# A planned instruction order: one pool of eight product banks, and longer gathers and loads in the plan

## The edit

Before, each kind of product had banks of its own, used in turn: two for p, three for q, two for v, one for mm. Now a product of any kind takes the free bank that the plan expects to be free earliest, with at most 3, 4, 2 and 1 banks held by the four kinds at a time, and at most six by p, q and mm together. The wait before a product is on whoever last held its bank (`bank_used`). The plan's model of time also changes: eight gathers of a source tile cost 12.8 us instead of 12.2, a load or store lands 7.0 us after its issue instead of 4.5, and a gather 6.0 us after instead of 3.8. All orders and the choice of halves are worked out anew from that. The products, and the operations on the other engines, are otherwise the same.

```diff
--- before.py
+++ after.py
@@ -37,6 +37,8 @@
 SQUARES, ROOTS, HALVED = 3, 2, 2
 MORE_ON_PE = 0.0
 LATER = 0.0
+BANKS, FOR_ROOTS = 8, 2
+AT_MOST = {"p": 3, "q": 4, "v": 2, "mm": 1}
 
 LOAD, LAYER, SKIP, LAST, ADD, OUT = "load", "layer", "skip", "last", "add", "out"
 SUM, TURN, GOES, KIND = "sum", "turn", "goes", "kind"
@@ -63,8 +65,9 @@
           "fetch_relations": "SP", "save": "SP", "store_sums": "SP", "store_rows": "SP"}
 COST = {"mm": 0.84, "v": 0.84, "high": 0.58, "square": 0.57, "rstd": 1.34, "evac": 0.58, "first": 0.67, "low": 0.65,
         "z": 0.67, "norm": 0.48, "pick": 0.64, "scan": 1.22, "add": 0.65, "unstage": 0.9, "join": 0.3, "put": 12.2,
-        "get": 12.2, "gather": 12.2, "gather_target": 12.2, "scatter": 12.2}
-SEEN, LANDED, GATHERED = 0.2, 4.5, 3.8
+        "get": 12.2, "gather": 12.8, "gather_target": 12.2, "scatter": 12.2}
+HOLDS = {"first": "p", "evac": "p", "join": "p", "z": "q", "rstd": "v", "scan": "mm"}
+SEEN, LANDED, GATHERED = 0.2, 7.0, 6.0
 
 
 class Plan:
@@ -80,6 +83,9 @@
         self.source_ready, self.landed, self.stored = {}, {}, [0] * (LAYERS + 1)
         self.next_sum, self.nodes_stored, self.slot_free = 0, [], {}
         self.held = []
+        self.bank_free, self.holder, self.holds = [0.0] * BANKS, [None] * BANKS, dict.fromkeys(AT_MOST, 0)
+        self.bank, self.bank_before = {}, {}
+        self.releases = []
         self.product_count, self.products_done = 0, {}
         for lane in lanes:
             for one, two in zip(lane, lane[1:]):
@@ -109,14 +115,12 @@
         def back(other, n):
             return 0.0 if i < n else at[other][i - n] if len(at[other]) > i - n else None
 
-        if kind == "p":
-            return 0.0 if i < 2 else self.freed.get(i - 2)
-        if kind == "q":
-            return back("z", 3)
+        if kind in ("p", "q"):
+            return self.some_bank(kind)
         if kind == "square":
             return back("v", SQUARES)
         if kind == "v":
-            return back("rstd", 2)
+            return self.some_bank(kind)
         if kind == "rstd":
             return back("z", ROOTS)
         if kind in ("high", "low"):
@@ -127,10 +131,13 @@
             l, t, r = st.layer, st.tile[1], i - st.k
             if r:
                 return 0.0
+            room = self.some_bank(kind)
+            if room is None:
+                return None
             first = self.landed.get(("relations", l), None if l < LAYERS else 0.0)
             if st.g and (len(at["scan"]) < st.g or first is None):
                 return None
-            return first if not st.g or first is None else max(first, at["scan"][st.g - 1])
+            return None if first is None else max(first, room, at["scan"][st.g - 1] if st.g else 0.0)
         if kind == "scan":
             return 0.0 if i < 2 else self.turned.get(i - 2)
         if kind == "evac":
@@ -153,6 +160,25 @@
             return self.picked_all.get((LAYERS - 1, st.tile[1]))
         return 0.0
 
+    def some_bank(self, kind):
+
+        if self.holds[kind] == AT_MOST[kind]:
+            return None
+        if kind != "v" and sum(self.holds.values()) - self.holds["v"] >= BANKS - FOR_ROOTS:
+            return None
+        free = [t for t in self.bank_free if t is not None]
+        return min(free) if free else None
+
+    def take_bank(self, kind, st):
+        _, b = min((t, b) for b, t in enumerate(self.bank_free) if t is not None)
+        self.bank[kind, st], self.bank_before[kind, st] = b, self.holder[b]
+        self.bank_free[b], self.holder[b] = None, (kind, st)
+        self.holds[kind] += 1
+
+    def give_bank(self, kind, st, done):
+        self.bank_free[self.bank[kind, st]] = done
+        self.holds[kind] -= 1
+
     def run(self):
         self.half_freed, self.turned, self.ring_freed, self.agg_freed, self.picked_all = {}, {}, {}, {}, {}
         while True:
@@ -187,6 +213,11 @@
         done = start + cost + SEEN
         self.at[kind].append(done)
         self.order[engine].append((kind, st))
+        if kind in ("p", "q", "v") or kind == "mm" and i == st.k:
+            self.take_bank(kind, st)
+        held = HOLDS.get(kind)
+        if held and not (kind == "evac" and st.tile[1] == ETILES - 1):
+            self.give_bank(held, st, done)
 
         if kind == "p":
             st.p = i
@@ -614,7 +645,28 @@
         turns = plan.turns
         turn_of = {(st.layer, st.tile[1]): st for st in turns}
         by_h = {st.h: st for kind, st in plan.order["ACT"] if kind == "high"}
-        by_p = {st.p: st for kind, st in plan.order["PE"] if kind == "p"}
+
+        def product_bank(kind, st):
+            return bank[plan.bank[kind, st]]
+
+        def bank_used(eng, kind, st):
+
+            if plan.bank_before[kind, st] is None:
+                return
+            held, used = plan.bank_before[kind, st]
+            if held == "q":
+                eng.wait_ge(s["z"], used.n + 1)
+            elif held == "v":
+                eng.wait_ge(s["ln"], used.n + 1)
+            elif held == "mm":
+                eng.wait_ge(s["scanned"], used.g + 1)
+            elif used.kind == TURN and used.tile[1] == ETILES - 1:
+                eng.wait_ge(s["joined"], used.layer + 1)
+            elif used.kind == TURN:
+                eng.wait_ge(s["sums"], used.g + 1)
+            else:
+                eng.wait_ge(s["first"], used.f + 1)
+
         products = {st.layer: st.k + st.rels for st in sum_steps}
         picked_for = {(st.layer, st.tile[1]): st.k + st.rels for st in sum_steps}
         nodes_in_lane = TILES // LANES
@@ -838,15 +890,8 @@
                     return slot(st.lane)
 
                 def product(st):
-                    dest = bank[st.p % 2]
-                    if st.p >= 2:
-                        used = by_p[st.p - 2]
-                        if used.kind == TURN and used.tile[1] == ETILES - 1:
-                            pe.wait_ge(s["joined"], used.layer + 1)
-                        elif used.kind == TURN:
-                            pe.wait_ge(s["sums"], used.g + 1)
-                        else:
-                            pe.wait_ge(s["first"], used.f + 1)
+                    dest = product_bank("p", st)
+                    bank_used(pe, "p", st)
                     if st.kind in (LOAD, SKIP):
                         last = turned(rows_of(st), dest)
                     elif st.kind == LAST:
@@ -871,19 +916,18 @@
 
                 def message_product(st, k):
                     r = k - st.k
-                    if r == 0 and st.g:
-                        pe.wait_ge(s["scanned"], st.g)
+                    if r == 0:
+                        bank_used(pe, "mm", st)
                     if r == 0 and st.layer < LAYERS:
                         pe.wait_ge(s[f"relation{st.layer % 2}"], 32 * (st.layer // 2 + 1))
                     w = w1_sb[:, r, :] if st.layer == LAYERS else rel[st.layer % 2][:, r, :]
                     pe.wait_ge(s["picked"], k + 1)
-                    pe.matmul(bank[7][:, 0:COLS], w, picked[k % PICKS][:, :], start=(r == 0),
+                    pe.matmul(product_bank("mm", st)[:, 0:COLS], w, picked[k % PICKS][:, :], start=(r == 0),
                               stop=(r == st.rels - 1)).then_inc(s["mm"], 1)
 
                 def centered(st):
-                    dest = bank[2 + st.n % 3][:, 0:COLS]
-                    if st.n >= 3:
-                        pe.wait_ge(s["z"], st.n - 2)
+                    dest = product_bank("q", st)[:, 0:COLS]
+                    bank_used(pe, "q", st)
                     if st.h is None:
                         summed(pe, st)
                         pe.matmul(dest, center[:, :], st.x, start=True, stop=True).then_inc(s["q"], 1)
@@ -895,9 +939,8 @@
 
                 def variance(st):
                     pe.wait_ge(s["square"], st.n + 1)
-                    if st.n >= 2:
-                        pe.wait_ge(s["ln"], st.n - 1)
-                    pe.matmul(bank[5 + st.n % 2][:, 0:COLS], mean[:, :], sq_buf[st.n % SQUARES], start=True,
+                    bank_used(pe, "v", st)
+                    pe.matmul(product_bank("v", st)[:, 0:COLS], mean[:, :], sq_buf[st.n % SQUARES], start=True,
                               stop=True).then_inc(s["v"], 1)
 
                 k = 0
@@ -918,7 +961,7 @@
                     act.wait_ge(s["q"], st.n + 1)
                     if st.n >= SQUARES:
                         act.wait_ge(s["v"], st.n - SQUARES + 1)
-                    act.activation(sq_buf[st.n % SQUARES], bank[2 + st.n % 3][:, 0:COLS], ACT.Square,
+                    act.activation(sq_buf[st.n % SQUARES], product_bank("q", st)[:, 0:COLS], ACT.Square,
                                    bias=left_out(st) if st.kind == LAYER and st.h is None else 0.0
                                    ).then_inc(s["square"], 1)
 
@@ -936,14 +979,14 @@
                     act.wait_ge(s["p"], st.p + 1)
                     if st.g >= 2:
```

(12 more changed lines are left out.)

## The computation

```python
def layer(x, params):                      # _L0_gnn_ref, scanned over 10 layers
    Wr, Wo, b, g, be = params
    h = jnp.einsum('nd,rdk->rnk', x, Wr)
    msg = h[annotation_edges_type, src]
    agg = jax.ops.segment_sum(msg, dst, num_segments=n_nodes)
    out = jax.nn.relu(agg + x @ Wo + b)
    y = out + x
    mu = jnp.mean(y, axis=-1, keepdims=True)
    var = jnp.mean(jnp.square(y - mu), axis=-1, keepdims=True)
    y = (y - mu) * jax.lax.rsqrt(var + LN_EPS) * g + be
    return (y, None)
...
x = _layernorm(x + _L0_gnn_ref(x, edge_index, edge_type_5, ...), axis=-1)
x = _layernorm(x + _L1_gnn_ref(x, L1_gnn_W, src, dst, edge_type_16), axis=-1)
```

## Baseline

| | |
|---|---|
| time, median of 3 | 6378.1 us (6370.4 to 6390.64) |
| profiled execution | 6378.65 us, span 6376.9 us |
| PE (TensorE matmul) busy | 5901.9 us, 93% |
| DVE (VectorE) busy | 5009.4 us, 79% |
| ACT (ScalarE) busy | 4076.2 us, 64% |
| POOL (GpSimd) busy | 3918.1 us, 61% |
| mean granted TensorE clock | 0.979 |

### One profiled run, no edit

One profiled execution on the slowest core, in us unless ns is written; L12 is line 12 of the kernel. 1 busy time (PEld: TensorE's weight loads), 2 busy tenths in 40 slices (PEclk: granted clock), 3 DMA queues, 4 the chain that ended last, 5 costly groups with the idle time before them and its releaser, 6 DMA issues. The chain is left out here.

```text
span 6376.9 us, 69177 instructions
## 1 busy us (share of the span) xinstructions
PE 5901.9 (93%) x18244; PEld 3031.9 (48%) x18244; DVE 5009.4 (79%) x7672; ACT 4076.2 (64%) x6852; POOL 3918.1 (61%) x3021
## 2 busy tenths in 40 slices
PE   5899998899989999999999999999899999998997
PEld 2345544454444444444444444444444455554553
DVE  5879886787778887877888778778798788876775
ACT  3776786566566565675656656657557554477875
POOL 6778877837828658378485583873846823117545
PEclk8999999999999999999999999999999999999999
DMA  6323211422323323223233222341442322223332
GB/s 75 42 63 84 60 24 18 74 61 39 61 61 53 57 56 66 47 46 74 49 53 65 54 52 56 60 62 38 78 85 42 53 52 61 71 89 91 106 93 61
DMA packets 305376, 387.76 MB, mean 61 GB/s; under 512 B 134787, under 2 KB 151226, under 8 KB 305002
## 3 DMA queue, kind: packets, MB, share of 16 engines
q1 hardware_dynamic: 167402, 297.66, 15.8%
q0 software_dynamic: 137600, 85.68, 14.1%
HBM read 201.32 MB, written 179.70 MB: 60 GB/s over the span
## 5 line engine op out<-in xcount | busy, mean ns | idle before, releaser
L747 POOL DMA_INDIRECT ring<-message_sums,owner x2000 | 2634.1, 1317 | 1472.1 <-issue 597.8
L946 ACT ACTIVATE work<-bank,eps 128x500 f32<-128x500 f32 x1775 | 1194.0, 673 | 1145.7 <-PE bank L900 941.5
L900 PE MATMUL bank<-work,mean 128*128 128x500 f32 x3550 | 1769.0, 591 | 40.9 <-ACT work L921 38.9
L863 PE MATMUL bank<-work,w_all 128*128 128x500 f32 x2500 | 1253.9, 589 | 41.4 <-DVE work L1042 19.7
L880 PE MATMUL bank<-picked,rel 128*128 128x500 f32 x2500 | 1170.6, 590 | 9.2 <-DVE picked L962 5.4
L948 ACT ACTIVATE work<-work 128x500 f32<-128x500 f32 x1775 | 1101.1, 620 | 56.2
L962 DVE SCALAR_TENSOR_TENSOR picked<-kind,source 128x500 f32<-128x500 uint8 x1650 | 1038.6, 675 | 106.4 <-PE bank L880 95.1
L1048 DVE SCALAR_TENSOR_TENSOR work<-bank,vec,work 128x500 f32<-128x500 f32 x1250 | 912.6, 733 | 236.8 <-PE bank L863 154.7
L900 PEld LDWEIGHTS bank<-work,mean 128*128 128x128 f32 x3550 | 633.0, 191 | 581.0 <-issue 403.0
L929 ACT ACTIVATE high<-work,vec 128x500 fp32r<-128x500 f32 x914 | 639.2, 704 | 408.1 <-PE bank L893 366.1
L892 PE MATMUL bank<-high,center_r 128*128 128x500 f32 x1247 | 841.2, 675 | 43.9 <-DVE work L1032 20.6
(11 more groups left out here) (105 smaller groups left out, 5952.8 us busy)
## 6 DMA issues: line engine op xcount, KB each, us to landing
message_sums<-sums SPq DMA_DIRECT2D x275, 250.0 KB
message_sums_of_layers<-sums SPq DMA_DIRECT2D x275, 250.0 KB
agg_rows<-message_sums_of_layers SPq DMA_DIRECT2D x220, 250.0 KB
ring<-message_sums,owner POOLq DMA_INDIRECT x2000, 4.0
rows<-in_x SPq DMA_DIRECT2D x100, 250.0 KB
out<-rows SPq DMA_DIRECT2D x100, 250.0 KB
rows<-message_sums_of_layers SPq DMA_DIRECT2D x55, 250.0 KB
stage<-in_edge_type SPq DMA_DIRECT2D x100, 125.0 KB, 5.2
```

The source lines that it names most:

```text
L747: pool.indirect_dma_start(dest[:, c * D:(c + 1) * D], None, a, bass.IndirectOffsetOnAxis(ap=index[:, at:at + 1], axis=0)).then_inc(done, 16)
L863: last = pe.matmul(dest[:, 0:COLS], weight(st), st.x, start=True, stop=agg is None, skip_group_check=True)
L900: pe.matmul(bank[5 + st.n % 2][:, 0:COLS], mean[:, :], sq_buf[st.n % SQUARES], start=True, stop=True).then_inc(s["v"], 1)
L946: act.activation(rstd, bank[5 + n % 2][:, 0:COLS], ACT.Ln, bias=eps[:, 0:1]).then_inc(s["ln"], 1)
```

## On the chip

Faster: a run takes 5.3% less time than it did.

The changed kernel took 6040.9 us (median of 4, 6034.8 to 6056.1) beside 6379.3 us for the kernel before on the same chip: a ratio of 0.9472, 95% interval 0.9448 to 0.9497. That is 338 us less; the prediction was 150 us less, with a range that ended at 6140 us. The profiled execution has a span of 6044.3 us.

A forecast was written before the change was run, and what follows sets the result against it. TensorE was taken to bound the kernel, busy 5901.9 of 6376.9 us, with 475 us idle to win from. Gather and load waits 165 plus small waits 15 minus new waits 30 gave 150 us less: 6230 us, between 6140 and 6350.

The forecast's parts named there:

- The main cause: Eight gathers take 12.9 us of GpSimd where the plan counted 12.2; over 25 tiles it falls some 18 us behind.
- 120 us less waiting for gathers: TensorE's waits for gathered message sums, 151.7 us in 54 waits: some 120 us expected to go.
- 45 us less for loads: TensorE's waits for loaded rows, 78.4 us: 45 us expected to go with the later landings in the plan.
- 30 us of new waits: Counting on later data costs some 30 us elsewhere: at the program's ends and through banks held by the wrong product.
- the busy time of TensorE: TensorE, busy 5901.9 us: to change only a little, by another number of centering products from halves; no term in the sum.
- 15 us, in small waits: Products run ahead when VectorE or ScalarE is late; small waits, such as 38.9 us for squares, shrink by perhaps 15 us.
- The rival: Fewer of 1247 centering products from halves, or a late step holding a bank, eat the gain: about 6420 us; slower, chance 0.10.
- The start: First 200 us of the program: the 83 us in which TensorE is idle stays.

## Looking back

### Why the prediction was right in direction and too small

**The main cause was foreseen.** The largest part of the 338 us comes from the plan's new times, the cost of the gathers above all. The plan before believed that eight gathers of a source tile take 12.2 us; GpSimd took (2634.1 + 597.8) / 250 = 12.9 us in the kernel before. It fell behind over the 25 tiles of a layer, and TensorE, whose order is fixed, stood before source tiles whose sums weren't there: 151.7 us in 54 waits. The trace has 7 to 23 us of idle time before source tiles in each of the ten layers, where a drift of 0.7 us over 25 tiles gives 18. With only the new times and the banks fixed as before, the kernel took 0.9649 of the time before, 3.5% of the 5.3%, and these waits were 34.4 us. With the pool and only the gather's cost corrected, it took 0.9594, with gather waits of 47.9 us; with the pool and only the longer landings 0.9758, with load waits of 32.6 us but gather waits of 165.9 us. So the correction of the gather's cost, which adds up from tile to tile, is the largest single part. Its waits show this well beyond what orders differ by; its share of the time is less sure, as orders of one plan lay up to 2.0 points apart.

**The waits on DMA.** The forecast was 120 us less waiting for gathers and 45 us less for loads. With the new times alone it was 117 and 42 us. In the changed kernel it was 88 and 22 us. The difference in the gathers is one wait at the first gathered sums: 19.8 us before, 0.4 us with the new times alone, 26.8 us in the changed kernel. All other gather waits fell from 131.9 to 34.0 and to 36.6 us. The load waits follow the order as much as the landings: they were 78.4 and 83.1 us in two orders of the kernel before, 56.6 and 79.6 us in two of the changed one. So the forecast of 45 us isn't borne out in the changed kernel. With the 30 us of new waits that the forecast allowed for taken off, 135 us were forecast here, and 110 us came.

**The step that failed: the busy time of TensorE was taken as fixed but for the halves, and put at nothing in the sum.** It fell by 135 us, 40% of the gain, with the same 18244 instructions. The forecast added up idle time only, and of that 150 us less were forecast and 197.5 us came. Three things are in the 135 us:
- Time at half clock. TensorE worked at 1.2 GHz for 172 us before and for 106 us in the changed kernel. Work that fills such time takes half of it at 2.4 GHz, so 33 us went with 66 us of it.
- 101 more centering products from halves. An fp32 product has its successor 0.84 us behind it, and the two halves take 0.22 and 0.23 us. That is 0.84 - 0.46 = 0.38 us each, 38 us in all. With as few halves as before the kernel took 0.9471 of before, the same as the changed kernel's 0.9472, and its busy time was still 87 us below that of the kernel before. The halves are in the busy time, but the gain doesn't depend on them.
- The number of waits. TensorE's records have 490 gaps before, 472 with the new times alone and 252 in the changed kernel, the shortest included. Each gap hides more than it shows: the product ahead of it is shown for 0.16 us longer than it needs, and the first product behind it has its successor 0.94 us behind it in the median, where it is 0.84 us without a gap. So 238 gaps less are 238 x (0.16 + 0.10) = 62 us, an estimate from these spacings, and 135 - 33 - 38 = 64 us were to be explained. With the new times alone, where the gaps hardly fell, half clock (43 us) and halves (78 x 0.38 = 30 us) make up 73 of the 74 us by which the busy time fell.

The Trainium skill, "Perfetto Trace Analysis", section "Identifying the Most-Contended Engine", says that the busy share of matmuls is no good measure of how close TensorE is to its limit. This case agrees: 93% busy before, and still 5.3% to gain, with a busy share of 95% after it.

**The pool was undersized.** The forecast gave it 15 us, in small waits. On top of the new times it took the kernel from 0.9649 to 0.9472, 1.8 points or 113 us: 51 us of idle time, and 61 us of busy time, most of it from the 220 gaps less. What it removes is TensorE's waiting before centering products for a VectorE step: 90 us before, 103 us with the new times and fixed banks, 27 us in the changed kernel. With the pool, but each kind limited to as many banks as it owned before, 30 us of it were left and the ratio was 0.9548, so this part comes from the free choice. One bank more for p and q shows in another wait: TensorE waited 58.7 us for squares with the old limits and 24.6 us in the changed kernel (38.9 us before); by time the two are not told apart from the accident of an order. The rival, that halves would become fewer or that a held bank would stall TensorE, with a time of 6420 us, didn't come: there were 101 more halves.

**The start did not stay as it was.** The forecast left the 83 us of idle time in the first 200 us untouched; 56 us were left. In the first 400 us 920 of its instructions ran instead of 778, some 45 us of work at 3 instructions per us. With the new times alone it was 823, with the pool alone 836, so it takes both.

**The accident of an order.** The plan is greedy, and a change of 0.05 or 0.1 us in a time that hardly matters changes the order from the start. Another order of the changed kernel took 0.9528, another one of the kernel before 0.9895. The two orders of each average 0.950 and 0.995, so about 4.5% of the 5.3% are the change, and the rest is which order was met; with two orders each this is an estimate. That the kernel before was met in its worse order is luck, and it made the gain larger than the plan alone does. The pool with the old times took 0.9945 in one order and 0.9746 in another. The first had a hole near 5690 us, with 40 instructions per 40 us instead of 150 and the clock at 0.50, which is at most half of the difference. The share of 113 us for the pool has this uncertainty, half a point to one. Why one tile is left alone there stays open.

### What to carry to other kernels

Where instruction orders are worked out from a model of time, compare each cost of the model with the mean in the trace; an error that adds up over a row of like operations (0.7 us in each of 25) left gather waits of 166 us, which a margin of 2.2 us more behind each gather did not lower. A buffer that any kind of product may take makes room for other work without more memory. When the waits of a bounding TensorE go, count also the half-clock time behind them and 0.26 us of hidden time for each wait that goes, however short, and compare two or three orders of the same plan before a per cent is called an effect.

### What the hardware showed that was not expected

Where one tile stands alone the clock makes the loss larger. In the pool with the old times, from the timeline of PE:

```profile
5693.05 2.00 PE L933 MATMUL bank<-work,center 128*128 128x500 f32 x2 [0.92 <-DVE work L1091]
5695.82 2.03 PE L943 MATMUL bank<-work,mean 128*128 128x500 f32 x2 [0.77 <-ACT work L964]
5701.02 2.01 PE L908 MATMUL bank<-work,w_all 128*128 128x500 f32 x2 [3.17 <-issue]
```

A product takes 2.00 us instead of 1.00 us, and its waits are only 0.8 to 3.2 us long; TensorE was busy for 24 of 40 us, and the clock stayed at 1.2 GHz through both slices. At 2.4 GHz the same work is 12 us.
